# Moving the work beside a two-way recurrence: where each piece stands and how large it is

**Profile.** How to read it: one execution, slowest core, us unless ns; L and a number is a source line. 1 busy time by engine, 2 the same in 40 slices (tenths; PEclk the granted TensorE clock), 3 DMA queues, 4 the chain that set the end, 5 groups by cost and what they waited for, 6 DMA issues and landing times.

```text
span 727.7 us, 29164 instructions
## 1 busy us (share of the span) xinstructions
PE 551.1 (76%) x10368; PEld 456.4 (63%) x10368; DVE 509.5 (70%) x3791; ACT 314.0 (43%) x1974; POOL 86.2 (12%) x280
## 2 busy tenths in 40 slices
PE   6997988887888888888876576776777677677753
PEld 5765777677777777777765455555555555556542
DVE  5787878877877877777876565665666566566565
ACT  3675555555555555555553233333333333333320
POOL 7674021000000000000000011011011001101101
PEclk9996555555555555555555555555555555555555
DMA  8990000000000000000000000000000000000000
GB/s 331 381 390 4 4 4 2 4 2 4 0 0 0 0 0 0 0 0 0 0 2 3 1 3 0 0 0 0 0 0 0 0 0 0 0 0 0 1 2 22
DMA packets 5757, 21.10 MB, mean 29 GB/s; under 512 B 2625, under 2 KB 2755, under 8 KB 3654
## 3 DMA queue, kind: packets, MB, share of 16 engines
q1 hardware_dynamic: 4134, 19.64, 7.1%
q0 software_dynamic: 768, 0.53, 0.3%
q10 hardware_dynamic: 800, 0.20, 0.1%
HBM read 19.98 MB, written 0.39 MB: 28 GB/s over the span
## 4 chain that ended last, share of the span: by engine, by line
issue 77%; DVE 6%; PE 6%; POOL 4%; DMA 3%; ACT 2%; POOLq 1%; SPq 0%; DVEq 0%
DMA X<-xg 3%; POOL rt L489 2%; PE p_a L501 1%; PE p_x L501 1%; PE p_b L501 1%; POOL ru L489 1%; PE zA L501 1%; DVE prod L1457 1%; POOL rstd L489 1%; DVE qsum L1168 1%; ACT p_x L1115 1%; DVE G L1463 1%; PE p_t L501 1%; POOLq L488 1%; DVE hb L1482 0%
## 5 line engine op out<-in xcount | busy, mean ns | idle before, releaser
L1115 ACT ACTIVATE p_x<-G 128x8 f32<-128x8 f32 x576 | 103.8, 180 | 219.0 <-DVE G L1463 219.0
L501 PE MATMUL zA<-ha,Ua 128*128 128x8 f16 x1152 | 113.7, 175 | 70.4 <-DVE ha L1476 68.2
L1457 DVE SCALAR_TENSOR_TENSOR prod<-G 128x16 f32<-128x16 f32 x576 | 101.2, 176 | 82.6 <-ACT G L1109 78.4
L1476 DVE TENSOR_TENSOR ha<-osc,p_x 128x8 f16<-128x8 f32 x576 | 93.8, 163 | 87.3 <-ACT p_x L1115 85.0
L501 PEld LDWEIGHTS zA<-ha,Ua 128*128 128x128 f16 x1152 | 81.5, 104 | 112.0 <-DVE ha L1476 104.8
L1109 ACT ACTIVATE G<-zA 128x24 f32<-128x24 f32 x384 | 72.7, 189 | 127.9 <-PE zA L501 126.1
L501 PE MATMUL zA<-ha,Ul 128*128 128x8 f16 x1152 | 105.8, 168 | 0.0
L1463 DVE SCALAR_TENSOR_TENSOR G<-prod 128x8 f32<-128x8 f32 x576 | 95.9, 167 | 6.6
L1469 DVE TENSOR_SCALAR osc<-G 128x8 f32<-128x8 f32 x576 | 95.0, 165 | 0.0
L501 PE MATMUL zA<-hb,Ua 128*128 128x8 f16 x1152 | 92.6, 174 | 2.0 <-DVE hb L1482 1.4
L501 PEld LDWEIGHTS zA<-ha,Ul 128*128 128x128 f16 x1152 | 85.9, 108 | 0.0
(11 more groups left out here) (282 smaller groups left out, 1574.8 us busy)
## 6 DMA issues: line engine op xcount, KB each, us to landing
X<-xg SPq DMA_DIRECT2D x8, 1024.0 KB, 14.7
XT<-xt SPq DMA_DIRECT2D x8, 1024.0 KB
ca<-packa SPq DMA_DIRECT2D x2, 512.0 KB, 15.8
ca<-packa SPq DMA_DIRECT2D x1, 768.0 KB, 16.2
ca<-packa SPq DMA_DIRECT2D x1, 264.5 KB, 3.0
emb<-table,hidx POOLq DMA_INDIRECT x16
ca<-packa SPq DMA_DIRECT2D x1, 210.5 KB, 16.1
out<-fin SPq DMA_DIRECT2D x2, 96.0 KB, 1.8
```

The costliest lines, as they stand in the source:

```text
L501: return pe.matmul(o, l, r, start=start, stop=stop, skip_group_check=True)
L1115: act.activation(tc[d], G[d][:, 1 - par, 0, :], ACT.Tanh, scale=0.5).then_inc(L["tanhc"][d], 1)
L1457: v.scalar_tensor_tensor(prod[d][:, :, :], G[d][:, par, 2:4, :], 1.0, G[d][:, par, 0:2, :], ALU.add, ALU.mult).then_inc(L["prod"][d], 1)
L1476: v.tensor_tensor(ha[d][:, :], osc[d][:, :], tc[d], ALU.mult).then_inc(L["ha"][d], 1)
```

**Old kernel.**

| What | before |
|---|---|
| median of 3 runs | 730.89 us (730.16 to 731.39) |
| the profiled execution | 729.57 us, span 727.7 us |
| PE / PEld busy | 551.1 us (76%) / 456.4 us (63%) |
| DVE busy | 509.5 us (70%) |
| ACT busy | 314.0 us (43%) |
| POOL busy | 86.2 us (12%) |

**Computes.**

```python
h = tok_ref(x, ...)                 # 8x8 strips of pixels: one query per strip, 8 heads, softmax over 64 pixels
h = concat([h, txt_ref(x_txt)], 1)  # hashed embeddings: sum over 2 hashes of hw * emb
# h: [8, 192, 64] (64 image tokens, 128 text tokens)
h = h + attn_ref(layernorm(h))      # below
h = h + ffn_ref(layernorm(h))       # the top half of the tokens by a router passes a GELU MLP

def attn_ref(x, ...):
    h_fwd = lstm(x @ Wf + bf, Uf)                # 192 steps, hidden 128
    h_bwd = lstm(x @ Wb + bb, Ub, reverse=True)  # 192 steps from the other end
    latent = concat([h_fwd, h_bwd])
    dec = lstm(repeat(latent) @ Wd + bd, Ud)     # 192 more steps
    return dec @ Wo + bo
```

**Change tried.** The strips' exponentials of the last strip are taken before the recurrence instead of behind half steps 0 to 3. The first half step of each direction leaves `recur` out, since the state is zero. GpSimd and VectorE swap two jobs ahead of the recurrence: the Newton steps of the roots go to GpSimd, and the low part `WC` of the encoder's input weights goes to VectorE; ScalarE's high part `WK` is made ahead of the squares. The pieces beside the recurrence are spread over 128 unrolled half steps instead of 96, many are cut to 64 columns instead of 128, several change their bank (`p_t`, `p_b`, `p_x1`) or engine (the squares of the early text and half of the sums' copies are now ScalarE's), and the image chunks' roots have more half steps between their seed and the matmul that spreads them.

```diff
-        TEXT_NEWTON = 9
+        TEXT_NEWTON = 12
-        BESIDE_CHUNKS = 3
-        NORM_AT = {EARLY: 28, EARLY + 1: 54}
+        BESIDE_CHUNKS = 4
+        CENTRE_AT = {EARLY: (19, 20), EARLY + 1: (53, 54)}
+        SPREAD_AT = {EARLY: (34, 35), EARLY + 1: (67, 68)}
...
-        HIGH_AT = (49, 50, 51, 52, 53, 54, 55, 57, 58, 59, 60, 61)
-        LOW_AT = (57, 58, 59, 64, 65, 66, 67, 68, 69, 70, 73, 74)
+        WEIGHT_PIECES = 24
+        HIGH_AT, LOW_AT = 84, 90
...
 # gpsimd, ahead of the recurrence
-            wx = A("Wx2", D)
-            pool.tensor_scalar(g_block(wx, 2), g_block(wx, 2), 2.0 * W_SCALE, None, ALU.mult).then_inc(S["wx_up"], 1)
-            pool.tensor_scalar(fio_blocks(wx, 2), fio_blocks(wx, 2), W_SCALE, None, ALU.mult).then_inc(S["wx_up"], 1)
-            pool.wait_ge(S["wx_up"], 2)
-            pool.tensor_tensor(WC[UP, :], wx, WK[UP, :], ALU.subtract).then_inc(S["wc"], 1)
+            pool.wait_ge(S["tvar"], 5)
+            for r in range(3):
+                for m, (o, a, b, op) in enumerate(((tr2, troot, troot, ALU.mult), (tr3, tr2, tv_nh, ALU.mult),
+                                                   (tr2, tr3, r_three, ALU.add), (troot, tr2, troot, ALU.mult))):
+                    pool.tensor_tensor(o[:, ROOTS], a[:, ROOTS], b[:, ROOTS], op).then_inc(S["tnewton"], 1)
+                    pool.wait_ge(S["tnewton"], 4 * r + m + 1)
...
 # tensor, the loop over strips
-                elif i == AHEAD - 1:
-                    pe.wait_ge(S["tnewton"], TEXT_NEWTON)
-                    spread_roots(0, EARLY, troot[:, TXT_CHUNKS:TXT_CHUNKS + EARLY], p_cen[:, 256:512])
                 if 0 <= i < STRIPS:
                     sums_out(i)
...
                     pixel_sums(i + 1)
+                if i == AHEAD - 1:
+                    pe.wait_ge(S["tnewton"], TEXT_NEWTON)
+                    spread_roots(0, EARLY, troot[:, TXT_CHUNKS:TXT_CHUNKS + EARLY], p_cen[:, 256:512])
...
 # tensor, beside(hs)
+            PIXEL_AT = (18, 21, 22, 25, 26, 29, 30, 33)
-                if hs in range(0, 4):
-                    late_sums_out(AHEAD, hs, p_x1)
-                elif hs in range(8, 12):
-                    last_probs_out(hs - 8)
-                elif hs in range(13, 19):
-                    late_attn_out(AHEAD, hs - 13, p_b)
-                elif hs in range(19, 27):
-                    last_pixel_sums((hs - 19) // 2, (hs - 19) % 2)
+                if hs in range(1, 5):
+                    late_sums_out(AHEAD, hs - 1)
+                elif hs in range(5, 9):
+                    last_probs_out(hs - 5)
+                elif hs in range(12, 18):
+                    late_attn_out(AHEAD, hs - 12, p_x1)
+                elif hs in PIXEL_AT:
+                    last_pixel_sums(PIXEL_AT.index(hs) // 2, PIXEL_AT.index(hs) % 2)
...
-                    elif hs == at + 14:
-                        pe.wait_ge(S["inewton"], 12 * q + 12)
-                        mm(p_cen[:, 256:256 + CC], rcol[:, c:c + 1].broadcast_to([128, 128]), A("ident")).then_inc(S["bc_mm"], 1)
+                    elif hs in SPREAD_AT[c]:
+                        h = SPREAD_AT[c].index(hs)
+                        if h == 0:
+                            pe.wait_ge(S["inewton"], 12 * q + 12)
+                        ins = mm(p_t[:, 256 + h * 64:320 + h * 64], rcol[:, c:c + 1].broadcast_to([128, 128]),
+                                 A("ident")[:, h * 64:h * 64 + 64])
...
 # tensor, enc_body
-                    recur(0, 0, t, u % 2)
+                    begin = extra is not None and t == 0
+                    if not begin:
+                        recur(0, 0, t, u % 2)
                     if u % 2 == 0:
-                        inputs(1, t)
+                        inputs(1, t, begin)
                     if extra is not None:
                         extra(2 * CH_T * c + 2 * u)
-                    recur(1, 1, t, u % 2)
+                    if not begin:
+                        recur(1, 1, t, u % 2)
...
 # scalar
+            last_exps(0)
+            last_exps(1)
             sums(AHEAD)
+            roots(1, 0, EARLY, p_cen[:, 256:512])
             act.wait_ge(S["tn_mm"], 1)
             act.activation(txt_cols(XK, slice(0, 128), 1), p_t[:, :], ACT.Copy, scale=X_SCALE).then_inc(S["xk_txt"], 1)
             image_high(1, 0, EARLY)
+            last_exps(2)
+            last_exps(3)
 
             def beside(hs):
-                if hs in range(0, 4):
-                    last_exps(hs)
-                elif hs in (5, 6):
-                    sums_up_half(AHEAD, hs - 5, p_x1)
+                if hs in range(4, 8):
+                    sums_part(AHEAD, hs - 4)
...
+                elif hs in range(HIGH_AT, HIGH_AT + WEIGHT_PIECES):
+                    decoder_high(hs - HIGH_AT)
...
 # vector
                 if i == AHEAD - 1:
-                    text_roots()
+                    text_seeds()
+                    v.wait_ge(S["wk"], 2)
+                    lows(WC[UP, :], A("Wx2", D), WK[UP, :], 2, W_SCALE, S["wc"])
...
-                if hs in range(0, 6):
-                    k = TXT_CHUNKS - 2 - hs // 2
-                    if hs % 2 == 0:
-                        text_low(k, p_t)
-                    else:
-                        text_ones(k)
+                if hs in range(0, 9):
+                    text_piece(TXT_CHUNKS - 2 - hs // 3, hs % 3, p_t)   # two of 64 columns, then the ones
...
+                elif hs in range(LOW_AT, LOW_AT + WEIGHT_PIECES):
+                    decoder_low(hs - LOW_AT)
```

More of the change, by code:

```diff
@@ L160, in build @@
         tmean, tssq = [sb(n, [128, TXT_CHUNKS]) for n in ("tmean", "tssq")]
-        tvar, tv_nh, troot, tr2 = [sb(n, [128, TXT_CHUNKS + EARLY]) for n in ("tvar", "tv_nh", "troot", "tr2")]
+        tvar, tv_nh, troot, tr2, tr3, r_three = [sb(n, [128, TXT_CHUNKS + EARLY]) for n in (
+            "tvar", "tv_nh", "troot", "tr2", "tr3", "r_three")]
         irt, iru, i_three = [sb(n, [128, 1]) for n in ("irt", "iru", "i_three")]
@@ L250, in build @@
         p_cen = p_x1
+        ROOTS = slice(TXT_CHUNKS // 2, TXT_CHUNKS + EARLY)
         LATE = range(EARLY, IMG_CHUNKS)
-        BESIDE_CHUNKS = 3
-        NORM_AT = {EARLY: 28, EARLY + 1: 54}
+        BESIDE_CHUNKS = 4
+        CENTRE_AT = {EARLY: (19, 20), EARLY + 1: (53, 54)}
+        SPREAD_AT = {EARLY: (34, 35), EARLY + 1: (67, 68)}
         def decoder_weights(n):
-            net, g = n // 4, n % 4
-            c = slice(g * 128, g * 128 + 128)
+            net, g, half = n // 8, n % 8 // 2, n % 2
+            c = slice(g * 128 + half * 64, g * 128 + half * 64 + 64)
             src = A(("Ud", "Wd0", "Wd1")[net])[:, c]
[L260 to L264, removed]
-        HIGH_AT = (49, 50, 51, 52, 53, 54, 55, 57, 58, 59, 60, 61)
-        LOW_AT = (57, 58, 59, 64, 65, 66, 67, 68, 69, 70, 73, 74)
+            at = (2 * 512 if net == 0 else (net - 1) * 512) + c.start
+            high, low = (Ua, Ul) if net == 0 else (Wda, Wdl)
+            return src, high[:, at:at + 64], low[:, at:at + 64], (2.0 if g == 0 else 1.0) * U_SCALE
+        WEIGHT_PIECES = 24
+        HIGH_AT, LOW_AT = 84, 90
         tc = [p_x0[:, B * (1 + d):B * (2 + d)] for d in range(2)]
@@ L457, in _, with image_newton @@
                 pool.tensor_scalar(A(w), A(w), 0.5, None, ALU.mult).then_inc(S["small_w"], 1)
-            text_centred(1, 0)
-            pool.wait_ge(S["memset"], 7)
+            pool.wait_ge(S["tsum"], 2)
+            pool.tensor_scalar(tmean[:, 0:half], tmean[:, 0:half], -1.0 / D, None, ALU.mult).then_inc(S["tmean"], 1)
             early = slice(0, half)
[L462 to L470, removed]
+            def image_newton(c):
                 q, col = c - EARLY, slice(c, c + 1)
@@ L479, in _ @@
                         pool.wait_ge(S["inewton"], 12 * q + 4 * r + m + 1)
+            image_newton(EARLY)
+            pool.wait_ge(S["eseed"], 4)
+            for r in range(3):
+                for m, (o, a, b, op) in enumerate(((ett[:, :], troot[:, early], troot[:, early], ALU.mult),
+                                                   (etu[:, :], ett[:, :], tv_nh[:, early], ALU.mult),
+                                                   (ett[:, :], etu[:, :], e_three[:, :], ALU.add),
+                                                   (troot[:, early], ett[:, :], troot[:, early], ALU.mult))):
+                    pool.tensor_tensor(o, a, b, op).then_inc(S["enewton"], 1)
+                    pool.wait_ge(S["enewton"], 4 * r + m + 1)
+            image_newton(EARLY + 1)
             def newton(k):
@@ L601, in late_attn_out @@
                 if k == 0:
-                    pe.wait_ge(S["exp"], STRIPS)
-                    pe.wait_ge(S["yrow"], n + 1)
+                    if n == AHEAD:
+                        pe.wait_ge(S["ys_up"], n + 1)
+                        pe.wait_ge(S["ys_down"], n + 1)
+                    else:
+                        pe.wait_ge(S["yrow"], n + 1)
                 if k < 2:
@@ L716, in beside @@
```

(184 more changed lines are left out.)

169 lines of the change are left out of this document (48 added, 121 removed).

**After the run.** The edit hardly moved the run time (-0.43%).

The kernel after takes 727.60 us (median of 6 runs, 727.16 to 728.96), the one before 730.44 us on the same chip: a ratio of 0.9957 with an interval of 0.9946 to 0.9968, or 2.8 us less by the medians. By that interval it is 0.3 to 0.5% faster.

What follows compares the result with a forecast made beforehand. The recurrence was taken to bound the kernel from about 62.7 us on, with 10.5 us lost to pieces beside it. -1.0 - 1.7 - 0.6 - 2.0 + 0.8 = -4.5 us gave 726.4 us, between 723.4 and 728.8.

Steps and rivals of the forecast that it cites:

- The exponentials leave the recurrence, -1.0 us: First half steps: an exponential behind one puts 0.25 us more between tanhs than in the loop; four leave, -1.0 us.
- TensorE's waits for GpSimd's roots go, -1.7 us: Image chunks' roots beside the recurrence: TensorE waited 1.7 us for GpSimd; the wider distance removes it, -1.7 us.
- The first half steps without zero matmuls, -0.6 us: Start of the recurrence: the first half steps lose their zero matmuls and the exponential between, estimated at -0.6 us.
- Pieces of 64 columns fit the gaps and, with the pixel sums' new places, give 2.0 us back: Beside the recurrence: gap-fitting pieces and pixel sums off half steps with inputs return about a quarter of 7.8 us, -2.0 us.
- The added pieces in half steps 96 to 127 and doubled counts, +0.8 us: Beside the recurrence: added pieces in half steps 96 to 127 and doubled counts cost some 0.8 us of the 2.0.
- The loop and the decoder stay: After the unrolled half steps: the loop itself and the decoder keep their time; only 10.5 us lost beside half steps can give.
- The start of the recurrence: nothing: Ahead of the recurrence: GpSimd's Newton chain is longer but VectorE, for which TensorE waited 1.8 us, is freed; nothing counted.
- The strongest way to slower: Ahead of and beside the recurrence: Newton/weights contention, first step 3 us late, finer pieces costing like whole; 733 us; slower 0.04.

**Why the prediction was right in direction and range, and too large in size.**

The prediction was faster, 726.4 us with 723.4 to 728.8; it came to 727.60. Its sum was -4.5 us, and 2.8 us came (730.44 to 727.60). Counted from the end of the last pixels' sums in the two profiled executions, 1.25 us were gained ahead of the first state of the recurrence, 0.58 us in half steps 0 to 7 and 1.66 us in half steps 8 to 69, where the waits for the roots were, and 0.93 us were lost behind half step 128. The causes that count: the two jobs ahead of the recurrence were swapped between GpSimd and VectorE (with the old jobs put back into the new kernel it took 731.67 us, slower than before, and the recurrence began 3.6 us later); TensorE no longer waits for the image chunks' late roots, because the spread, the matmul that copies them to all partitions, stands further behind GpSimd's Newton steps (with the spread moved forward again 729.07 us); and the exponentials stand ahead of the recurrence (put back beside it, 728.85 us). Each of the three is needed for the result of 727.60, and none is all of it.

- *The exponentials leave the recurrence, -1.0 us.* Right: putting them back lengthened the first eight half steps from 7.72 to 8.67 us, and left the start where it was.
- *TensorE's waits for GpSimd's roots go, -1.7 us.* Right in mechanism, and in size between two readings. In the kernel before, the later spread alone gave 1.2 us in the trace and 0.9 us by the ratio of the times (0.9987), since one of the two spreads then met other matmuls; in the kernel after, the earlier spread cost 2.1 us in the trace, collisions included. The wait as the profile lists it is not the price by itself: what stands at the new place counts as well.
- *The first half steps without zero matmuls, -0.6 us.* Half of it: from the first input matmul to the first state 1.19 us instead of 1.52, so -0.33. That the zero matmuls are the cause was not tried by itself.
- *Pieces of 64 columns fit the gaps and, with the pixel sums' new places, give 2.0 us back.* This step failed for the pieces and held for the pixel sums. The decoder's weights in 12 whole pieces took 727.35 us, the same as in 24 half ones. A half step took 0.92 us with a whole piece on ScalarE, 0.87 with a half one, and 0.81 with none: halving the columns about halved the loss, and doubled the number of pieces. For the text the same shows in the traces: a piece of 128 columns and the ones behind it (`text_ones`) took two half steps of 1.03 and 0.77 us before, and three of 0.95, 0.88 and 0.77 after, 0.17 and 0.16 us over undisturbed ones. The new places of the pixel sums are worth up to 0.8 us by the traces: before, the eight half steps beside them took 7.28 us, 0.78 over undisturbed ones, with 1.00 or 1.01 us for each of four; after, half steps 24 to 31, beside four of the sums, took 0.81 or 0.82 us each. Half steps 8 to 69 together gained 1.66 us, no more than the waits for the roots were to give, so other pieces took this back again; which ones was not separated, beyond one half step of 1.15 us in which TensorE came late from the matmul of the variance. The squares of the text, which ScalarE took over, cost as much as the old way (727.53 us with the old way).
- *The added pieces in half steps 96 to 127 and doubled counts, +0.8 us.* The new pieces and the other edits beside the exponentials cost 0.37 us in the first eight half steps. Half steps 96 to 127 took 26.98 us, as before (26.95): before they were the loop's first pass, 0.6 us over the next one, after they hold pieces and the loop starts 32 half steps later.
- *The loop and the decoder stay.* Not quite: from half step 128 to the end the kernel after took 0.93 us more, 0.39 of them in the first 32 half steps, where its loop now begins. The rest is no larger than what kernels with the same code there differ by (0.84 us), and its cause stays open.
- *The start of the recurrence: nothing.* Wrong, and it hid part of the miss: counted from the last pixels' sums it came 0.92 us earlier. The prediction saw the longer Newton chain on GpSimd and took it for a balance. What bounded the start before was another chain: TensorE's text matmul waited 0.74 us for VectorE's two `txt` instructions, which took 1.87 us where GpSimd was making `WC` (2.14 us). After, they took 1.18 us and began 0.47 us sooner, because the roots are spread after the pixel sums, and TensorE did not wait for them. How the 0.92 us divide between the swapped jobs and the new order was not separated. The Trainium skill, in "SBUF — State Buffer", under "Who interferes with whom", says that a VectorE instruction with two inputs in SBUF contends with a GpSimd instruction that reads SBUF, and that the port pair they share is an exclusive lock. With the old jobs in the new kernel the trace agrees: `tr`, six elements with two such inputs, began 0.09 us behind `WC`, took 2.06 us and ended with it, where it takes 0.17 us alone. The trace of the kernel before agrees only in part: beside a GpSimd instruction of 2.12 us one `tr` took 0.83 us, and the next four of its chain took 0.17 us each while that instruction was still listed as running.

The strongest way to slower was that GpSimd's Newton steps and VectorE's weights would slow each other and start the recurrence 3 us late. They do meet (one Newton instruction took 0.79 us instead of 0.20), once, and it is the old division that starts late in this order, by 3.6 us.

**What to carry to other kernels.**

Of two engines that get in each other's way, as VectorE and GpSimd did here, give the chain of tiny instructions to the one that is slow at bulk work, and the bulk to the faster one: here two instructions of 0.41 and 0.94 us on VectorE took the place of 5 us on GpSimd, beside which a six-element instruction of the chain could last 2 us. Beside a recurrence that no engine fills, move the pieces that lengthen a half step out of it if some engine waits ahead of it anyway, and put a matmul far enough behind the chain that feeds it, at a place that is free; cutting pieces finer gives nothing when the number of disturbed half steps grows as fast as the disturbance falls. And compare such kernels from a mark in the trace (the last pixels are in), since here the landing of the pixels moved the start by 1.5 us between profiled executions of two kernels with the same code up to there.

**What was not expected of the hardware.**

The same six-element VectorE instruction took 0.17, 0.83 and 2.06 us, by what GpSimd did beside it. And the loop's first pass of 32 half steps took 26.95 us before and 26.76 after, where the next passes took 26.37 and 26.42, although it began at another half step; with the text's squares done the old way in the kernel after it took only 26.49. The cause stays open, as does what else lies in the 0.93 us behind half step 128, a stretch that differed by 0.84 us among kernels with the same code there.
